# Softmax denominators by one reciprocal, with wider weight transfers and start-up constants as scheduled steps, in a vision-transformer block on eight cores

**Profiler page.** How to read it: one execution, slowest core, us unless ns; L and a number is a source line. 1 busy time by engine, 2 the same in 40 slices (tenths; PEclk the granted TensorE clock), 3 DMA queues, 4 the chain that set the end, 5 groups by cost and what they waited for, 6 DMA issues and landing times.

```text
span 337.3 us, 8213 instructions; the slowest of 8 cores (325.3 to 337.3 us)
## 1 busy us (share of the span) xinstructions
PE 282.3 (84%) x3373; PEld 213.9 (63%) x3373; DVE 209.8 (62%) x450; ACT 157.6 (47%) x368; POOL 88.0 (26%) x115
## 2 busy tenths in 40 slices
PE   0569989878899999989898899698799979988763
PEld 0256657655779788976675587475767758676443
DVE  7666445558789696824749536958525594695252
ACT  1501535623455657674431574444365536735450
POOL 6212589596189954000000000000000000000000
PEclk9976979996999999999979999997899999999896
DMA  7998995993429100000000000000000000000001
GB/s 172 224 231 130 214 266 110 277 285 106 124 69 260 30 3 2 0 21 2 2 0 20 2 3 0 2 20 3 0 20 2 20 2 0 2 3 21 0 2 37
DMA packets 13700, 22.64 MB, mean 67 GB/s; under 512 B 8264, under 2 KB 10781, under 8 KB 13662
## 3 DMA queue, kind: packets, MB, share of 16 engines
q1 hardware_dynamic: 13662, 22.11, 26.6%
HBM read 20.89 MB, written 1.21 MB: 66 GB/s over the span
## 4 chain that ended last, share of the span: by engine, by line
PE 62%; DVE 14%; ACT 9%; DMA 6%; issue 6%; POOL 2%; SPq 0%; DVEq 0%; POOLq 0%
PE banks L947 8%; PE banks L732 5%; PE banks L990 5%; ACT probs L1172 5%; PE banks L956 4%; PE banks L745 4%; PE banks L724 4%; DVE mxp L1382 3%; DMA cen<-in_cls_tok_dram 3%; PE banks L757 3%; DVE mxn L1273 3%; DMA xs<-in_x_dram 3%; PE banks L978 3%; PE banks L827 3%; PE banks L741 2%
## 5 line engine op out<-in xcount | busy, mean ns | idle before, releaser
L1382 DVE TENSOR_REDUCE mxp<-banks 128x4 f32<-128x788 f32 x48 | 45.2, 971 | 10.9 <-PE banks L724 10.7
L1273 DVE TENSOR_REDUCE mxn<-banks 69x4 f32<-69x788 f32 (+2 forms) x48 | 37.7, 826 | 20.4 <-PE banks L745 20.2
L1172 ACT ACTIVATE probs<-banks 128x788 f32<-128x788 f32 x48 | 36.9, 833 | 17.4 <-PE banks L732 17.3
L668 POOL TENSOR_TENSOR xs<-xs 112x896 f32<-112x896 f32 x18 | 37.6, 2098 | 11.0 <-DMA xs<-in_x_dram 11.0
L691 POOL TENSOR_TENSOR rstd<-rstd,minus_half 128x2 f32<-128x2 f32 x8 | 5.5, 693 | 129.0 <-DVE rstd L1315 127.5
L1096 ACT ACTIVATE p<-banks 128x788 f32<-128x788 f32 (+2 forms) x48 | 27.2, 611 | 12.9 <-PE banks L757 12.5
L732 PE MATMUL banks<-qs,ks 32*128 32x197 f32 x384 | 21.9, 346 | 6.4 <-ACT probs L1172 3.0
L1254 DVE TENSOR_REDUCE part<-xs 112x14 f32<-112x448 f32 (+1 forms) x24 | 22.4, 958 | 5.4 <-POOL xs L674 3.9
L724 PE MATMUL banks<-ks,qk 16*128 16x197 f32 x384 | 22.8, 354 | 2.2 <-ACT o_t L1002 0.6
L706 PE MATMUL banks<-ident_b 128*128 128x512 bf16 x43 | 14.1, 442 | 12.0 <-DVEq L1208 10.4
L732 PEld LDWEIGHTS banks<-qs,ks 32*128 32x128 f32 x384 | 15.7, 184 | 11.4 <-ACT probs L1172 4.4
(11 more groups left out here) (212 smaller groups left out, 608.3 us busy)
## 6 DMA issues: line engine op xcount, KB each, us to landing
xs<-in_x_dram SPq DMA_DIRECT2D x24, 784.0 KB, 10.0
out_dram<-y SPq DMA_DIRECT2D x8, 96.0 KB
probs<-in_L_ffn_Wqkv_dram SPq DMA_DIRECT2D x1, 432.0 KB
out_dram<-y SPq DMA_DIRECT2D x8, 51.8 KB
probs<-in_L_attn_w_attn_dram SPq DMA_DIRECT2D x1, 288.0 KB
probs<-in_L_ffn_Bm_dram SPq DMA_DIRECT2D x6, 48.0 KB, 11.3
probs<-in_L_attn_w_attn_dram SPq DMA_DIRECT2D x1, 144.0 KB
probs<-in_L_ffn_Wproj_dram SPq DMA_DIRECT2D x6, 24.0 KB, 13.3
```

Of the source, the lines that this page charges most:

```text
L668: pool.tensor_tensor(x_rows[:, 0:XF // 2], x_rows[:, 0:XF // 2], x_rows[:, XF // 2:XF], ALU.add).then_inc(pool_done, 1)
L1172: act.activation(dst, groups(f"st2_{n}", i, 2, SL)[:, g:g + 2, :, 0:T], ACT.Exp, scale=SC2).then_inc(act_done, 1)
L1273: dve.tensor_reduce(dst, scores, AX.X, ALU.max, negate=True).then_inc(dve_done, 1)
L1382: dve.tensor_reduce(dst, groups(f"mx2_{n}", i, 2, SL)[:, g:g + 2, :, 0:T], AX.X, ALU.max, negate=True).then_inc(dve_done, 1)
```

**Starting point.**

| what | value |
|---|---|
| time, median of 2 runs | 339.7 us (338.78 to 340.62) |
| the profiled execution | 339.01 us |
| its span on the slowest core (core 1) | 337.3 us; the other cores 325.3 to 336.3 us |
| mean granted TensorE clock, core 1 and core 0 | 0.940 and 0.979 |
| busy: PE, DVE, ACT, POOL | 282.3, 209.8, 157.6, 88.0 us |
| chain that ended last, by engine | PE 62%, DVE 14%, ACT 9%, DMA 6%, issue 6% |
| queue q1, packets and bytes | 13662 packets, 22.11 MB |
| packets under 512 bytes | 8264 |

**Task.**

```python
h = pool16x16_sum(x) @ channel_weights            # (64,12,224,224) -> (64,196,192)
h = concat([cls_tok, h])                          # 197 tokens
# block 1: causal attention, 12 heads of 16, after a layernorm
q, k, v = split(layernorm(h) @ w_attn + b_attn)
scores = where(causal, -inf, q @ k.T * 192 ** -0.5)
h = h + (softmax(scores) @ v) @ w_proj + b_proj
# block 2: 8 experts of rank 16, the top 2 of a softmax, add to q, k and v; full attention
probs = softmax(xf @ Wg.T + bg); top_w, top_idx = top_k(probs, 2)
delta = einsum((einsum(xf, A) + ba) * combine, Bm) + combine @ bb
q, k, v = split(xf @ Wqkv.T + bqkv + 2.0 * delta)
h = h + softmax(q @ k.T * 16 ** -0.5) @ v @ Wproj.T + bproj
```

**Modification.** The inverse of the denominators is one reciprocal on VectorE, in both attentions:

```diff
-                elif step == "newton_a2":
-                    dve.wait_ge(act_done, at(i, "inverse2"))
-                    dve.tensor_tensor(den2[i % 2][:], den2[i % 2][:], inv2[i % 2][:], ALU.mult).then_inc(dve_done, 1)
-                elif step == "newton_b2":
-                    dve.wait_ge(dve_done, at(i, "newton_a2"))
-                    dve.scalar_tensor_tensor(inv2[i % 2][:], den2[i % 2][:], 2.0, inv2[i % 2][:], ALU.subtract, ALU.mult).then_inc(dve_done, 1)
+                elif step == "inverse2":
+                    dve.wait_ge(dve_done, at(i, "den2"))
+                    dve.reciprocal(inv2[i % 2][:], den2[i % 2][:]).then_inc(dve_done, 1)
                 elif step == "heads2":
-                    dve.scalar_tensor_tensor(o_t2[i % 2][:, :, 0:T], o_t2[i % 2][:, :, 0:T], -1.0, inv2[i % 2][:],
-                                             ALU.mult, ALU.mult).then_inc(dve_done, 1)
+                    dve.tensor_tensor(o_t2[i % 2][:, :, 0:T], o_t2[i % 2][:, :, 0:T], inv2[i % 2][:], ALU.mult).then_inc(dve_done, 1)
...
-                elif step == "log2":
-                    act.activation(inv2[i % 2][:], den2[i % 2][:], ACT.Ln).then_inc(act_done, 1)
-                elif step == "inverse2":
-                    act.activation(inv2[i % 2][:], inv2[i % 2][:], ACT.Exp, scale=-1.0).then_inc(act_done, 1)
```

Two weight tensors come in long runs and are then rearranged by one ScalarE pass each (`spaced_b`, `spaced_p`):

```diff
-            "weights_c": [(nat_b[:, m, :].rearrange("p (e r) -> p e r", e=E), bm_src[m]) for m in range(6)],
-            "weights_d": [(nat_p[:, m, t, :, 0:DH], pr_src[m, :, t]) for m in range(2) for t in range(3)]
-            + [(nat_p[:, m, 0, 0, DH:DH + 1], bproj.rearrange("(m p a) -> m p a", p=GR, a=1)[m]) for m in range(2)],
+            "weights_c": [(nat_m[:, :, :], Bm.rearrange("e (p m) r -> p e (m r)", m=8))],
+            "weights_d": [(nat_w[:, :, :], Wproj.rearrange("(m p) d -> p m d", p=GR))],
+            "weights_e": [(wp2[DH:DH + 1, 0, :], bproj.rearrange("(a d) -> a d", a=1))],
```

The wait of TensorE and ScalarE for all constants is gone; the constants are steps (`consts_cen`, `consts_ident`, `consts_rows`, `consts_block`, `cen_zeros`, `fold_zeros`, `score_zeros`, `late_zeros`, `token_rows`), and each user waits for those that it reads:

```diff
-            pe.wait_ge(const_ready, 1)
-            pe.sem_inc(pe_done, 1)
-            pe.wait_ge(dve_done, 1)
+            pe.wait_ge(pool_done, at(0, "consts_ident"))
```

The causal scores come in two steps rather than three, cut at row 118 of 197 rather than 128, so the maxima take four waits rather than six per image and the exponentials four rather than six:

```diff
+        raw_spans = {"0": ((0, (0, 1), 0), (1, (0,), 2 * QA)), "1": ((0, (2,), 0), (1, (1, 2), QA))}
+        shifted_spans = {"0": ((0, (0, 1), 0),), "1": ((0, (2,), 0), (1, (0, 1, 2), SL))}
...
-                    dve.tensor_reduce(dst, scores, AX.X, ALU.max, negate=True).then_inc(dve_done, 1)
+                    for t, quads, c0 in raw_spans[step[5]]:
+                        rows, nk = (QA, T - QA)[t], (QA, T)[t]
+                        ins = dve.tensor_reduce(mxn[0:rows, t, quads[0]:quads[-1] + 1, g:g + 2, NQ].rearrange("p m g -> p g m"),
+                                                cols(f"mx1_{step[5]}", i, c0, len(quads), nk, rows)[:, g:g + 2], AX.X, ALU.max, negate=True)
+                    ins.then_inc(dve_done, 1)
```

The marked keys are made from the copy of q and k in SBUF rather than from PSUM. The PLAN, the PSUM banks and the fillers are new throughout, so the order of the steps on every engine changes. `load_cen` now follows two x tiles rather than three; the fillers rise from 43 to 81:

```diff
-    "load_cen": (207,),
+    "load_cen": (566,),
...
-    ('out2', 7): 4,
+    ('mt2', 7): 5,
+    ('av2', 6): 1,
+    ('out2', 7): 14,
```

More of the change, by code:

```diff
@@ L184 @@
-    "fold": (1891,),
-    "mix_fold": (2064,),
-    "out_fold": (5100,),
-    "turn_q": (3058,),
-    "turn_k": (3287,),
-    "turn_v": (3184,),
-    "turn_p": (5481,),
-    "turn_r": (3591,),
[3 rows of a table added]
+    "store": (12240, 15358, 17120, 19882, 24452, 26291, 28061, 28839),
+    "load_cen": (566,),
+    "load_wa": (742,),
+    "weights_a": (2026,),
+    "weights_b": (2337,),
+    "weights_c": (963,),
+    "weights_d": (1008,),
+    "weights_e": (8002,),
[11 rows of a table added]
+    "consts_cen": (405,),
+    "consts_ident": (30,),
@@ new lines @@
+    "consts_rows": (164,),
+    "consts_block": (790,),
+    "masks": (560,),
[3 rows of a table added]
+    "scaled": (2615, 3371, 5750, 6974, 12161, 13503, 16497, 18143),
[8 rows of a table added]
+    "stats": (5841, 6072, 9429, 11113, 16819, 18178, 22394, 22991),
+    "moments": (5906, 6264, 9565, 11329, 16884, 18243, 22460, 23057),
+    "token_var": (5934, 6400, 9593, 11571, 16912, 18271, 22488, 23085),
+    "normal": (6124, 6616, 9789, 11668, 17009, 18368, 22760, 23246),
+    "rtop": (6574, 7165, 10767, 12286, 17920, 19882, 23304, 23818),
@@ new lines @@
+    "rkeys": (6601, 7250, 10794, 12314, 17947, 19909, 23427, 24159),
+    "rneg": (6608, 7192, 10801, 12353, 17954, 19916, 23331, 23900),
+    "rmark": (6673, 7269, 10914, 12434, 17967, 19929, 23447, 24179),
+    "rpick": (6715, 7370, 11002, 12475, 18048, 20070, 23488, 24220),
+    "rinv": (6702, 7336, 10942, 12484, 18057, 20062, 23497, 24152),
+    "rcomb": (6827, 7432, 11024, 12504, 18077, 20091, 23517, 24303),
+    "weighted": (6937, 7538, 11080, 12523, 18096, 20110, 23536, 24322),
[11 rows of a table added]
+    "result": (12188, 15306, 17067, 19830, 24399, 26239, 28009, 28786),
@@ new lines @@
+    "centre": (1013,),
+    "cen_turned": (1845,),
+    "folded": (2022,),
+    "blocks": (2056,),
+    "marks": (1535,),
+    "cen_zeros": (85,),
+    "patch_rows": (949,),
+    "fold_zeros": (111,),
+    "token_rows": (431,),
+    "score_zeros": (242,),
+    "late_zeros": (1876,),
+    "pooled_rows": (1785, 2829, 4817, 6121, 9241, 10237, 12890, 11307),
+    "squares": (2085, 2973, 5400, 6689, 9449, 11163, 14588, 14803),
+    "deviation_cols": (2464, 3127, 5553, 6843, 10884, 12457, 14770, 16150),
[8 rows of a table added]
@@ new lines @@
+    "hidden": (5770, 6021, 9379, 10903, 16572, 18127, 22344, 22941),
+    "xt_high": (6375, 6769, 10417, 11942, 17619, 18780, 22985, 23601),
+    "xt_low": (6348, 6796, 10498, 12089, 17645, 18806, 23011, 23628),
+    "logits": (6554, 7145, 10747, 12256, 17894, 19862, 23267, 23790),
+    "rexp": (6630, 7264, 10825, 12380, 17976, 19990, 23353, 23922),
+    "hwt_rows": (7077, 7985, 11338, 12961, 18276, 20278, 23727, 24673),
+    "weight_rows": (7105, 8013, 11225, 12921, 18236, 20239, 23688, 24634),
[9 rows of a table added]
@@ new lines @@
+    "weight_pads": (1816,),
+    "pads": (446,),
+    "mix_rows": (2482,),
+    "out_rows": (3409,),
+    "turned_q": (3908,),
+    "turned_k": (3822,),
+    "turned_v": (4232,),
+    "turned_b": (3187,),
+    "turned_p": (3319,),
+    "turned_r": (3757,),
+    "spaced_b": (2860,),
+    "spaced_p": (3145,),
+    "pooled": (1670, 2715, 4702, 6007, 9126, 10044, 12743, 11192),
+    "tokens": (2000, 2888, 5315, 6333, 9364, 11079, 14504, 14682),
+    "spread": (2510, 3280, 5600, 6944, 12131, 13473, 16118, 18113),
[9 rows of a table added]
@@ L192 @@
+    "route": (6446, 6850, 10633, 12148, 17786, 19755, 23159, 23682),
+    "hwt": (7019, 7791, 11149, 12695, 18156, 20180, 23630, 24575),
[11 rows of a table added]
+    "cen_turn": (1100,),
+    "fold": (1904,),
+    "mix_fold": (2302,),
+    "out_fold": (3297,),
+    "turn_q": (3776,),
+    "turn_k": (3742,),
+    "turn_v": (4185,),
+    "turn_b": (3120,),
+    "turn_p": (3215,),
+    "turn_r": (3719,),
 }
 SLOTS = {
-    "pooled": (1, 0, 4, 5, 7, 2, 1, 3),
-    "tokens": (6, 2, 2, 3, 7, 3, 0, 7),
-    "spread": (1, 4, 0, 3, 3, 2, 0, 3),
[11 rows of a table removed]
@@ L232 @@
+    "mix_fold": (5,),
+    "out_fold": (0,),
+    "turn_q": (5,),
+    "turn_k": (4,),
+    "turn_v": (0,),
+    "turn_b": (6,),
+    "turn_p": (4,),
+    "turn_r": (1,),
 }
 FILLS = {
-    ('cen_turn', 0): 12,
-    ('pooled', 0): 4,
-    ('spread', 0): 5,
-    ('mix1', 0): 2,
-    ('turn_v', 0): 3,
-    ('turn_k', 0): 1,
-    ('mx1_2', 1): 1,
-    ('spread', 3): 1,
-    ('spread', 6): 2,
-    ('st1_2', 5): 1,
-    ('out1', 5): 2,
-    ('xt', 6): 1,
-    ('hwt', 7): 1,
-    ('av2', 7): 3,
-    ('out2', 7): 4,
+    ('cen_turn', 0): 11,
@@ L251 @@
+    ('pooled', 0): 13,
+    ('fold', 0): 1,
+    ('tokens', 0): 3,
+    ('mix_fold', 0): 6,
+    ('spread', 0): 5,
+    ('mix1', 2): 1,
+    ('xt', 0): 1,
+    ('route', 0): 2,
+    ('route', 1): 2,
+    ('st1_1', 2): 1,
+    ('st2_0', 1): 1,
+    ('tokens', 6): 2,
+    ('st2_2', 2): 1,
+    ('xt', 4): 2,
+    ('mt2', 3): 1,
+    ('mx1_0', 6): 1,
+    ('out1', 7): 3,
+    ('hwt', 6): 2,
+    ('mx2_0', 6): 1,
+    ('out2', 5): 1,
+    ('mt2', 7): 5,
+    ('av2', 6): 1,
+    ('out2', 7): 14,
 }
@@ L255 @@
 WIDTH.update({step: 4 for step in PE_STEPS if step == "mix1" or step[:2] in ("mx", "st")})
-WIDTH.update({step: 2 for step in ("mt1", "qk2", "av2", "turn_q", "turn_k", "turn_v", "turn_p")})
+WIDTH.update({step: 2 for step in ("mt1", "qk2", "av2", "turn_b", "turn_p")})
 READERS = {
@@ L298 @@
          for engine, steps in STEPS.items()}
-VALUE = {job: n + 2 for jobs in ORDER.values() for n, job in enumerate(jobs)}
+VALUE = {job: n + 1 for jobs in ORDER.values() for n, job in enumerate(jobs)}
 def at(i, *steps, before=(), depth=1):
@@ L357, in build @@
     GR = 6 * DH
+    BP = 3 * D // 8
+    QA = 118
     SL = 256
@@ L395, in groups, with cols @@
                 "p g (m k) -> p g m k", k=pitch)
+        def cols(step, i, c0, quads, pitch, parts=128):
+            return place(step, i)[0:parts, :].rearrange("p (g n) -> p g n", n=BK)[:, :, c0:c0 + quads * pitch].rearrange(
+                "p g (m k) -> p g m k", k=pitch)
```

(197 more changed lines are left out.)

249 lines of the change are left out of this document (82 added, 167 removed), and 200 rows, old and new, of tables (PLAN, SLOTS).

**Estimate beforehand.** The prediction took TensorE to bound the kernel, busy for 282.3 of 337.3 us. Savings of 3.3 us (tail), 3 us (start) and 7 us (idle time between) summed to about 13 us, so 326 us, range 316 to 350 us.

**Effect.** Slower: a run takes 7.2% more time than it did.

The changed kernel is slower: 1.072 times the time of the kernel before, 95% interval 1.065 to 1.079. Its runs have a median of 368.67 us (361.97 to 377.05) against 339.71 us (338.2 to 342.41).

A forecast was written before the change was run, and what follows sets the result against it.

The forecast's parts named there:

- If that runs like the shuffles of the same shapes, at 0.60 and 0.81 us: Both attentions' inversion: with reciprocals at that price, VectorE loses about 12 us of work in all and ScalarE about 20 us.
- the cheap case: Both attentions: the new reciprocal runs like a shuffle of its shape; faster by over 2% was given 0.63.
- The strongest way to the other side is the reciprocal itself: VectorE in both attentions: reciprocals take some 5 and 3.5 us, maxima come late, about 355 us; slower by over 2%: 0.24.
- Most of that is off the path: Both attentions: most of the work taken from VectorE (about 12 us) and ScalarE (about 20 us) does not shorten the path.
- The tail: Last image, copied shares to last projection: 5.8 us become about 2.4 us of shuffle, reciprocal and product, saving 3.3 us.
- The start: Channel weights land at 11.76 us; one x tile less ahead and no wait for all constants save about 3 us.
- Some 7 of the 22 us of idle time between: TensorE between start and tail: shorter chains, fewer causal-score waits and fewer small weight packets fill some 7 us of idle time.

**Why the prediction was wrong.**

The main cause of the slowdown is the duration of the VectorE reciprocal on wide tiles. It took 3.85 us for 128x591 and 2.61 us for 128x394, 51.7 us in all on an engine that ran 209.8 us before. A kernel with everything else of the change kept and a pass of ordinary cost in place of each reciprocal (the minimum of the denominators with themselves, so the division is left out) took 317.5 us, 6.4% less than before; with the reciprocal it was 7.2% slower than before. With the reciprocal put alone into the kernel before, that took 383.9 us, 12.7% more.

- **"If that runs like the shuffles of the same shapes, at 0.60 and 0.81 us": this is the step that failed.** The prediction priced the new reciprocal like a shuffle and summed from there to 326 us. Between the two shapes the reciprocal costs (3846 - 2614) / 197 = 6.25 ns per further element; the shuffles cost 1.1 ns. VectorE therefore gained 28 us where the prediction took 12 us from it. The only reciprocal in the trace of before had 2 elements and took 158 ns, and at that size the fixed part hides the price of an element. The prediction said so, and nevertheless gave the cheap case the larger chance, with no row to carry it. The Trainium skill, "VectorE: DVE Perf Modes", section "First, the fixed hardware budget", says that the reciprocal runs as an iterative divide in hardware, with a repeat count of 8. The traces agree that it costs several times the shuffle's price per element: it was 5.7 times here.
- **"The strongest way to the other side is the reciprocal itself" named the right cause, with sizes that were off.** This was the case that the prediction held to be less likely: a reciprocal that costs eight times the shuffle per element, and maxima that come late behind it. It put the reciprocals at 5 and 3.5 us and so 68 - 23 = 45 us more work on VectorE, where 28 us were measured, and the time at 355 us, where 365 us were measured. So less added work than it assumed cost more time. What it left out is how TensorE answers. Going from the cheap pass to the reciprocal added 38 us to VectorE's busy time but 51 us to the span of the slowest core: TensorE idled 31 us more, and its same 3445 matmuls took 20 us longer. Over the eight cores the medians are 46, 32 and 14 us. The 96 matmuls of the second attention's output projection went from 331 to 449 ns each. In the last image, after 3.2 us without work, TensorE had a granted clock of 0.50 (1.2 GHz), and twelve of them took 4.2 us; where fillers had kept it busy (2.44 of the 2.50 us before), the clock was 1.00 (2.4 GHz), and they took 2.2 us. The Trainium skill, "TensorE: Matmul & The Clock Gate", section "What's actually happening", says that the throttled clock is the default and that activity releases it; the rows of this stretch agree.
- **"Most of that is off the path" was said of work taken away from VectorE and ScalarE; work added to VectorE was not off the path.** ScalarE lost 15 us of work, and the kernel was slower all the same. With each reciprocal moved behind the product of its attention, so that nothing read it, the kernel still took about 356 us, and only some 17% of what the cheap pass gives back came back. The cost is not mainly the longer way from the denominators to the projection: VectorE takes its steps in order, and what stands behind a reciprocal comes late. TensorE waited 4.1 us for row maxima and 4.3 us for normalised tokens in that kernel, and 1.0 and 0.9 us in the one with the cheap pass.
- **The tail: "saves 3.3 us" was the right mechanism with the wrong duration.** From the copied shares to the last projection passed 5.8 us before, 5.6 us after, and 2.5 us with the cheap pass, near the 2.4 us forecast. At the lower clock the last projection also took 2 us longer than with the cheap pass.
- **The start: "should save about 3 us" failed.** The channel weights were in use 4.6 us earlier (10.73 against 15.31 us), but the first image's mixing matmuls began at 34.16 us, against 32.59 us; over the eight cores the medians are 33.2 and 31.8 us. On the chain that ended last the landing of an x tile, 11.06 us from 7.61 to 18.67 us, stands in the place that the channel weights' landing had, 11.76 us from 3.52 to 15.28 us: taking one wait away brought up the next.
- **"Some 7 of the 22 us of idle time between" was mis-sized.** The trace of before has more idle time there: from 20.0 to 325.2 us TensorE was idle for 305.2 - 270.3 = 34.9 us. With the cheap pass the kernel was 21 us faster than before, where the prediction's sum was 13 us. The tail gave its 3.3 us, with 1.1 us more in the last projection (2.23 against 3.30 us), and the start nothing, so by this estimate some 17 us came from between. That gain goes with the cheap pass. With logarithm, exponential and two corrections put back into the new order, the kernel took 350.3 us, 3.5% more than before, and TensorE was idle for 15.0 us ahead of the two output projections, against 4.7 us before.

What stays open: how the 21 us of the cheap case divide between the shorter inversion itself, the new order with its fillers, the merged causal steps and the wider transfers. No run took them apart, and none had the cheap pass in the kernel before.

**What to carry to other kernels.**

An instruction whose only instance in the trace is tiny has no known price per element: find its cost at the width in question before counting it as one pass, above all when the code to be replaced goes a long way round it. Four short operations on two engines can beat one long one on the engine that feeds the bottleneck. In a kernel with a fixed order of steps, the cost of a long instruction can be more than its duration: here 38 us on VectorE became 51 us of span on the slowest core, part idle time on TensorE and part a lower clock after that idle time. An order of steps is made for the durations that it was made with: the same new order went with a kernel 6.4% faster than before with a short pass in it, and 3.5% slower with the four operations of before put into it.

**What the runs showed of the hardware that was not expected.**

- The float32 reciprocal on VectorE took 3.85 us at 128x591, 2.61 us at 128x394 and 0.16 us at 128x2: 6.25 ns per further element over a fixed part of about 0.15 us (2614 - 394 x 6.25 = 152 ns). It varied by less than 1% within a run and was the same in three kernels.
- TensorE's busy time is not a constant when another engine slows down. The same 3445 matmuls were busy for 279.3 us with the cheap pass, 291.2 us with the four-step inversion and 299.1 us with the reciprocal, each on its slowest core, where the mean granted clock was 0.973, 0.936 and 0.913.
